# Half-array Gram matmuls, diagonal blocks by way of DRAM, and 24 one-hot lookups in a recommender tower

### What does this kernel compute?

```python
e = jnp.stack([tbl_0[ids[:, 0]], ..., tbl_38[ids[:, 38]]], axis=1)      # 512 x 39 x 16
x = e
outs = []
for W in (W0, W1):                                # W0: 128 x 39*39, W1: 128 x 128*39
    last = x.shape[1]
    inter = (x[:, :, None, :] * e[:, None, :, :]).reshape(B, last * F, D)
    x = jnp.einsum('bid,hi->bhd', inter, W)
    outs.append(x.sum(axis=-1))
z = jnp.concatenate(outs, axis=-1)
h = jnp.concatenate([z, dense_ctx], axis=1)
h = jnp.maximum(h @ W_top1 + b_top1, 0.0)
h = jnp.maximum(h @ W_top2 + b_top2, 0.0)
y = h @ W_top3
```

### Which lines change?

- Tiles 1 and 2 look up ten small tables each by one-hot matmul, not four; tile 3 keeps four. The 24 pieces go in three batches of eight. Their one-hot rows are built on ScalarE (Abs, then Relu) instead of VectorE.
- The split embeddings of a tile are stored to DRAM, and `e_diag` is loaded from there. `emb_rows` and `take_emb_rows` go.
- A Gram matmul over 128 rows and 320 columns becomes two over 64 rows and 160 columns, into two banks. ScalarE evicts two groups at once (640 elements per partition), and does so ahead of rounding the next product.
- The embeddings' split and transposed buffers change their layouts, constants load in another order, and the dense inputs are rounded later. Three matmuls on unused data (`keep_busy`) stand before tile 0's steps.

```diff
-LATE = 4
+LATE = [SMALL, NA, NA, 4]
+LATER = [(t, f) for t in range(1, TILES) for f in range(LATE[t])]
+BATCH = 8
+BATCHES = [LATER[i:i + BATCH] for i in range(0, len(LATER), BATCH)]
 ...
+        e_dram = nc.dram_tensor("e_dram", (TILES, P, D, SPLIT), F32, kind="Internal")
 ...
-        emb_split = sb("emb_split", [P, SPLIT, D])
-        embT = sb("embT", [SPLIT, P, D], F32R)
+        emb_split = sb("emb_split", [P, D, SPLIT])
+        embT = sb("embT", [SPLIT, P // HB, D, HB], F32R)
 ...
-        e_rows = sb("e_rows", [P, 2, NG, SPLIT])
-        e_diag = [sb(f"e_diag{i}", [P, NG, 2, GB, GF], F32R) for i in range(COLS)]
-        ones_sb = sb("ones_sb", [P, GB])
+        e_diag = [sb(f"e_diag{i}", [P, NG, HB, 2 * GF], F32R) for i in range(COLS)]
 ...
+                sp.wait_ge(emb_lo_done, count(tile, PARTS, PARTS))
+                sp.dma_start(e_dram[tile, :, :, :], emb_split[:, :, :]).then_inc(emb_stored, 16)
+                sp.wait_ge(emb_stored, 16 * (tile + 1))
+                if tile == 0:
+                    sp.wait_ge(diag_zero, COLS)
+                for c in range(COLS):
+                    if tile > 0:
+                        sp.wait_ge(g_done, count(tile, 2 * COLS, 2 * (c - COLS + 1)))
+                    for i in range(GB):
+                        half, k = divmod(i, HB)
+                        sample = tile * P + c * CB + i
+                        to = e_diag[c][slice(half * 64 + k, half * 64 + 64, HB), :, k, 0:SPLIT].bitcast(F32)
+                        rows = bass.AP(e_dram, sample * D * SPLIT, [[SPLIT, D], [GB * D * SPLIT, NG], [1, SPLIT]])
+                        sp.dma_start(to, rows).then_inc(diag_in[c], 16)
+
+            for t in range(TILES):
 ...
-            def emb_rows(tile, c):
-                t_turn(tile, ("tr", c))
-                for g in range(NG):
-                    b0 = (c % COLS) * CB + g * GB
-                    mm = nc.tensor.transpose(
-                        t_ps[:, g * SPLIT:(g + 1) * SPLIT],
-                        samples(b0, GB).bitcast(F32),
-                        ident_sb[0:SPLIT, 0:SPLIT])
-                mm.then_inc(t_full, 1)
 ...
-            def gram(tile, c, g):
-
-                if g == 0:
-                    if c != -3:
-                        pe.wait_ge(t_free, t_count(tile, ("xT", c)))
-
+            def gram(tile, c, h):
+
+                if h == 0:
+                    pe.wait_ge(t_free, t_count(tile - 1, ("xT", 1)) if c == -3 else t_count(tile, ("xT", c)))
                     pe.wait_ge(diag_in[c % COLS], count(tile, 16 * GB, 16 * GB if c >= 0 else 0))
-                if tile > 0 or g > 1:
-                    pe.wait_ge(g_taken, count(tile, SLOTS, NG * c + g - 1))
-                if tile > 0 and (c, g) == (0, 1):
+                if tile > 0 or h > 0:
+                    pe.wait_ge(g_taken, count(tile, 2 * COLS, 2 * c + h))
+                if tile > 0 and (c, h) == (0, 0):
                     pe.wait_ge(z_taken, 2 * tile)
-                o = gz_ps[g % 2][:, 0:GB * GF]
-                e_hi = e_diag[c % COLS][:, g, 0, :, :].rearrange("p b f -> p (b f)")
-                e_lo = e_diag[c % COLS][:, g, 1, :, :].rearrange("p b f -> p (b f)")
-                nc.tensor.matmul(o, x1T_hi[:, c % COLS, g, :], e_hi, start=True, stop=False)
-                nc.tensor.matmul(o, x1T_hi[:, c % COLS, g, :], e_lo, start=False, stop=False)
-                nc.tensor.matmul(o, x1T_lo[:, c % COLS, g, :], e_hi, start=False, stop=True).then_inc(g_done, 1)
+                for g in range(2 * h, 2 * h + 2):
+                    outs = [gz_pair[:, a, g % 2 * HB * GF:(g % 2 + 1) * HB * GF].rearrange("p (b f) -> p b f", f=GF)
+                            for a in range(2)]
+                    for a in range(2):
+                        rows = slice(64 * a, 64 * a + 64)
+                        nc.tensor.matmul(outs[a], x1T_hi[rows, c % COLS, g, :], e_diag[c % COLS][rows, g, :, 0:GF],
+                                         start=True, stop=False)
+                    for a in range(2):
+                        rows = slice(64 * a, 64 * a + 64)
+                        nc.tensor.matmul(outs[a], x1T_hi[rows, c % COLS, g, :],
+                                         e_diag[c % COLS][rows, g, :, GF:2 * GF], start=False, stop=False)
+                    for a in range(2):
+                        rows = slice(64 * a, 64 * a + 64)
+                        mm = nc.tensor.matmul(outs[a], x1T_lo[rows, c % COLS, g, :],
+                                              e_diag[c % COLS][rows, g, :, 0:GF], start=False, stop=True)
+                mm.then_inc(g_done, 1)
 ...
+            def spread_batch(i):
+
+                if i < 2:
+                    pe.wait_ge(picked_done, 3 + i)
+                else:
+                    pe.wait_ge(apart_done, i)
+                for k, (t, f) in enumerate(BATCHES[i]):
+                    mm = spread(f, KEYS_A, t * P, eighth(sel_ps[i > 0], k))
+                mm.then_inc(spread_done, 1)
+
+            def find_batch(i):
+
+                pe.wait_ge(hot_later_done, i + 1)
+                if i == 0:
+                    pe.wait_ge(picked_done, 1)
+                elif i == 2:
+                    pe.wait_ge(picked_done, 5)
+                for k, (_, f) in enumerate(BATCHES[i]):
+                    mm = find_a(hot_l[i][:, k * P:(k + 1) * P], f, eighth([gz_pair, sel_ps[0]][i % 2], k))
+                mm.then_inc(found_done, 1)
+
+            def keep_busy(times, n):
+
+                for _ in range(times):
+                    nc.tensor.matmul(sel_ps[1][:, 0, 0:n], small_a[0:KEYS_A, 0:P], small_a[0:KEYS_A, 0:n],
+                                     start=True, stop=True)
 ...
+            spread_batch(0)
+            spread_batch(1)
+            find_batch(0)
+            spread_batch(2)
+            find_batch(1)
+            find_batch(2)
+            keep_busy(2, 512)
 ...
-            def take_emb_rows(tile, c):
-                act.wait_ge(t_full, t_count(tile, ("tr", c)))
-
-                if tile > 0 or c > 1:
-                    act.wait_ge(diag_in[(c - 2) % COLS], count(tile, 16 * GB, 0 if c <= 1 else 16 * GB))
-                copy(e_rows[:, c % 2, :, :].rearrange("p n f -> p (n f)"), t_ps[:, 0:NG * SPLIT]).then_inc(t_free, 1)
 ...
-            def take_gram(tile, c, g):
-                act.wait_ge(g_done, count(tile, SLOTS, NG * c + g + 1))
-                if c == -4 and g == 0 and tile > 1:
+            def take_gram(tile, c, h):
+                act.wait_ge(g_done, count(tile, 2 * COLS, 2 * c + h + 1))
+                if c == -4 and h == 0 and tile > 1:
                     act.wait_ge(z_taken, 2 * (tile - 1))
-                b0 = (c % COLS) * CB + g * GB
-                copy(gram_sb[:, :, b0:b0 + GB].rearrange("p j b -> p b j"),
-                     gz_ps[g % 2][:, 0:GB * GF].rearrange("p (b j) -> p b j", b=GB)).then_inc(g_taken, 1)
+                b0 = (c % COLS) * CB + 2 * h * GB
+                copy(gram_sb[:, :, b0:b0 + 2 * GB].rearrange("p j (a b) -> p a b j", a=2),
+                     gz_pair[:, :, 0:GB * GF].rearrange("p a (b j) -> p a b j", j=GF)).then_inc(g_taken, 1)
 ...
+                        take_gram(tile, -4, 0)
+                    if n in (-2, -1):
+                        take_gram(tile, -3, n + 2)
+                    if 1 <= n < 5 and not first:
+                        take_gram(tile, (n - 1) // 2 - 2, (n - 1) % 2)
                     if n + 1 < 0 or not last:
                         products_hi(tile, n + 1)
-                    if n == BEGIN:
-                        for g in range(2):
-                            take_gram(tile, -4, g)
-                    if n in (-2, -1):
-                        for g in range(2):
-                            take_gram(tile, -3, 2 * (n + 2) + g)
-                    if 1 <= n < 5 and not first:
-                        for i in range(2 * n - 2, 2 * n):
-                            take_gram(tile, i // NG - 2, i % NG)
-                    if n == -4:
-                        take_emb_rows(tile, -1)
-                        if not last:
-                            for q in range(4):
-                                take_embT(tile, q)
+                    if n == -4 and not last:
 ...
+            def hot_batch(i):
+
+                n = len(BATCHES[i]) * P
+                source = sel_ps[i > 0][0:KEYS_A, :, :].rearrange("k a n -> k (a n)")
+                act.wait_ge(spread_done, 3 + i)
+                if i > 0:
+                    act.wait_ge(hot_later_done, i)
+                nc.scalar.activation(apart[:, 0:n], source[:, 0:n], ACT.Abs,
+                                     bias=marks_sb[0:KEYS_A, MARKS - 2:MARKS - 1]).then_inc(apart_done, 1)
+                act.wait_ge(apart_done, i + 1)
+                nc.scalar.activation(hot_l[i][:, 0:n], apart[:, 0:n], ACT.Relu, scale=-1.0,
+                                     bias=marks_sb[0:KEYS_A, MARKS - 1:MARKS]).then_inc(hot_later_done, 1)
 ...
+            def pick_batch(i):
+
```

(168 more changed lines are left out.)

129 lines of the change are left out of this document (58 added, 71 removed).

### What does the profiler show before the change?

The page is one execution under the profiler, slowest core; times in us unless marked ns, Lnnn a source line. Parts: engine busy times, 40 slices in busy tenths (PEclk is TensorE's granted clock), DMA queues, the critical chain, the costliest instruction groups (busy, mean ns, idle before and its releaser), DMA issues.

```text
span 267.6 us, 3691 instructions
## 1 busy us (share of the span) xinstructions
PE 228.8 (85%) x1306; PEld 196.1 (73%) x1306; DVE 181.8 (68%) x225; ACT 165.8 (62%) x260; POOL 137.2 (51%) x130
## 2 busy tenths in 40 slices
PE   1873457977948999999899999998999999879996
PEld 1853444755736788998777889876788998669994
DVE  3499958689824989767769985776988659552200
ACT  6922034564638889426998963389898157799122
POOL 4778778787777887787778778750000000000000
PEclk9996756899995999999999999999999999999999
DMA  6996000021121001111220021212001010210000
GB/s 185 272 369 210 6 10 7 5 30 19 21 31 23 12 5 21 18 18 19 28 35 9 8 29 11 27 15 32 8 0 23 4 25 0 33 19 0 2 0 0
DMA packets 25713, 10.63 MB, mean 40 GB/s; under 512 B 21880, under 2 KB 24536, under 8 KB 25487
## 3 DMA queue, kind: packets, MB, share of 16 engines
q1 hardware_dynamic: 21663, 9.36, 14.4%
q0 software_dynamic: 4032, 1.04, 4.3%
HBM read 7.82 MB, written 0.00 MB: 29 GB/s over the span
## 4 chain that ended last, share of the span: by engine, by line
POOL 51%; PE 23%; issue 15%; ACT 7%; DMA 2%; DVE 1%; POOLq 0%; ACTq 0%
POOL emb L350 51%; PE gz_ps L478 7%; ACT gram_sb L657 3%; PE x_ps L446 2%; PE x_ps L447 2%; PE x_ps L448 2%; PE sel_ps L427 1%; ACT prod_hi L657 1%; PE gz_ps L468 1%; ACT embT L657 1%; PE gz_ps L470 1%; PE gz_ps L469 1%; DMA emb<-tbl_dram,ids_sb 1%; DMA ids_sb<-ids_dram 1%; PE sel_ps L641 1%
## 5 line engine op out<-in xcount | busy, mean ns | idle before, releaser
L350 POOL DMA_INDIRECT emb<-tbl_dram,ids_sb x126 | 137.0, 1088 | 40.9 <-issue 38.1
L827 DVE TENSOR_TENSOR prod_lo<-prod,prod_hi 128x1024 fp32r<-128x1024 f32 x48 | 58.6, 1221 | 24.0 <-ACT prod_hi L657 23.6
L657 ACT ACTIVATE prod_hi<-prod 128x1024 fp32r<-128x1024 f32 x64 | 60.4, 946 | 17.4 <-DVE prod L853 16.6
L853 DVE TENSOR_TENSOR prod<-sel_ps,base_sb 128x1024 f32<-128x1024 f32 x48 | 58.4, 1219 | 9.8 <-PE sel_ps L427 7.6
L446 PE MATMUL x_ps<-prod_hi,w_hi 128*128 128x512 f32 x96 | 40.2, 419 | 5.0 <-DVE prod_lo L827 3.4
L657 ACT ACTIVATE gram_sb<-gz_ps 128x320 f32<-128x320 f32 x64 | 42.5, 772 | 2.6 <-PE gz_ps L470 2.6
L478 PEld LDWEIGHTS gz_ps<-gram_sb,w_sb 128*128 128x128 f32 x312 | 37.1, 192 | 2.7 <-ACT gram_sb L657 1.7
L447 PE MATMUL x_ps<-prod_lo,w_hi 128*128 128x512 f32 x96 | 38.8, 404 | 0.0
L448 PE MATMUL x_ps<-prod_hi,w_lo 128*128 128x512 f32 x96 | 38.3, 399 | 0.0
L478 PE MATMUL gz_ps<-gram_sb,w_sb 128*128 128x128 f32 x312 | 37.7, 276 | 0.5 <-ACT gram_sb L657 0.5
L427 PE MATMUL sel_ps<-embT,sel_r 78*128 78x512 f32 x96 | 33.2, 430 | 2.2 <-ACT embT L657 1.1
(11 more groups left out here) (120 smaller groups left out, 313.8 us busy)
## 6 DMA issues: line engine op xcount, KB each, us to landing
w_sb<-w_dram SPq DMA_DIRECT2D x1, 2496.0 KB, 15.9
e_diag<-e_rows SPq DMA_DIRECT2D x128, 19.5 KB
emb<-tbl_dram,ids_sb POOLq DMA_INDIRECT x126, 2.4
wt_sb<-wt_dram SPq DMA_DIRECT2D x2, 512.0 KB, 16.7
gram_sb<-tables_a_dram SPq DMA_DIRECT2D x1, 640.0 KB, 4.7
gram_sb<-tables_b_dram SPq DMA_DIRECT2D x1, 640.0 KB, 7.1
prod<-w0a_dram SPq DMA_DIRECT2D x1, 448.0 KB
prod<-w0b_dram SPq DMA_DIRECT2D x1, 448.0 KB
```

Source lines behind the costliest of these rows:

```text
L350: pool.indirect_dma_start(emb[:, tile, f * D:(f + 1) * D], None, tables[f], bass.IndirectOffsetOnAxis(ap=ids_sb[:, tile * F + f:tile * F + ...
L657: return nc.scalar.activation(o, i, ACT.Copy)
L827: return nc.vector.tensor_tensor(o, whole, hi, ALU.subtract)
L853: nc.vector.tensor_tensor(prod[:, s, :, :], sel_ps[s % 2][:, :, :], base, ALU.mult).then_inc(mult_done, 1)
```

### How fast was the old version?

| what | before |
| --- | --- |
| time, median of 3 (lowest to highest) | 268.52 us (267.01 to 269.11) |
| profiled execution: time, and its span | 269.44 us, 267.6 us |
| TensorE matmul busy | 228.8 us (85%) |
| VectorE busy | 181.8 us (68%) |
| ScalarE busy | 165.8 us (62%) |
| GpSimd busy | 137.2 us (51%) |
| indirect gathers on GpSimd | 126, 1088 ns each, 0.3 us between two |
| share of the chain that ended last | GpSimd 51%, TensorE 23%, issue 15%, ScalarE 7% |
| Gram eviction on ScalarE, 128x320 | 64, 772 ns each |
| eviction of `e_rows`, 128x312 | 16, 443 ns each |

### What happened to the run time?

Run time went up by 14.2%.

| what | before | after |
| --- | --- | --- |
| time, median | 268.07 us | 308.97 us (305.97 to 312.42) |
| ratio, 95% interval | 1 | 1.1416 [1.1355, 1.1476] |
| transposes of tiles 0, 1, 2, 3 start at (us) | 35.0, 81.5, 131.5, 180.5 | 47.0, 96.8, 155.1, 208.9 |
| from tile 3's transposes to the end of the span | 87.1 us | 101.1 us |
| mean granted TensorE clock, profiled execution | 0.949 | 0.851 |

The profiled execution after, 311.8 us, is one of the slower ones; every ratio in this document compares undisturbed executions, here of 306 us with a mean granted clock of 0.871 to 0.882. Slower by 14%, where 251 us, faster by 6.5%, was forecast.

A forecast was written before the change was run, and what follows sets the result against it. GpSimd's gathers and a nearly full TensorE were taken as almost level bounds. 267.6 - 16.6 - 4 = 247 us of span, about 249 us as timed, plus 2 us gave 251 us, range 244 to 260 us.

The forecast's parts named there:

- 12 gathers fewer bring the last tile 16.6 us earlier: GpSimd's gathers, 126 to 114 at 1.38 us each: the last lands at 163.1 us, 16.6 us earlier, if TensorE keeps up.
- TensorE falls from 48 to 43 us per tile: TensorE's work per tile: some 48 us falls to about 43 us, so it wants the last tile at about 161 us.
- up to 3.5 us per tile off for half arrays: Gram matmuls on TensorE: a tile's 48 take 7 us; split into overlapping halves, they save up to 3.5 us.
- 1.8 us for transposes: Embedding transposes on TensorE: four steps of 0.44 us per tile go away.
- shrink by 4 us for the same reasons: The 87.9 us behind the last tile's gate: another 4 us saved by the dropped transposes and half-array Gram matmuls.
- 2 us for the new order on ScalarE and the way through DRAM: 2 us added because ScalarE evicts Gram pairs ahead of rounding, and diagonal stores and loads pass through DRAM.
- the halves do not overlap, 278 us: Rival for Gram matmuls: 384 take 46 us against 29 us, kernel about 278 us; slower by over 1% given 0.05.

### Why was the prediction wrong?

The change made the kernel 14% slower, 38 us by the ratio, because TensorE was made to wait for ScalarE around every pair of Gram groups (two groups of eight samples that are now evicted together), and because the start was delayed by one load of constants. In runs that undid one thing after another:

| undone | ratio to before | worth |
| --- | --- | --- |
| nothing | 1.1416 | |
| load of the selector constants with 80 rows, not 79 | 1.1034 alone | 10 us |
| ScalarE rounds the product first, evicts the Gram pair second | 1.0918 alone | 13 us |
| both of these | 1.0532 | 24 us |
| and full-array Gram matmuls, still one pair of banks | 1.0378 | 4 us more |
| and two banks in turn, each evicted alone | 0.9903 | 13 us more |

The order and the single pair are the main cause: 26 us of the 41 us that came back. With the order changed, VectorE waited 49.4 us for rounded products; with it undone, 24.5 us, as in the kernel before (24.0 us). The order alone, put into the kernel before, cost 4.0%, 10.6 us.

- **Step: 12 gathers fewer bring the last tile 16.6 us earlier.** The forecast tied this to TensorE getting there too, and it did not. The gathers were done earlier: the last one started at 154.8 us, not 177.4 us. But tile 3 started at 208.9 us, not 163 us. Even with everything in the table undone it started at 181.2 us, against 180.5 us before, though the last gather was issued by 165.5 us. GpSimd and TensorE had been level; taking 16 us from one leaves the other. (The rows give 1.40 us per gather, 176.5 us over 126, not 1.38; that moves the sum by 0.2 us.)
- **Step: TensorE falls from 48 to 43 us per tile.** This is the step that failed. In the kernel after, tiles 1 to 3 started 58.3 and 53.8 us apart. The forecast took up to 3.5 us per tile off for half arrays and 1.8 us for transposes. The half arrays gave nothing: around two groups they take 1.15 us and the full arrays 1.11 us, and with the order undone and one pair kept, tiles 1 to 3 started 49.7 and 49.8 us apart with half arrays and 49.9 us apart with full ones. The transposes gave about what was forecast: with them gone, full arrays and two banks, a tile took 47.6 us, against 50.0 and 49.0 us before. What comes behind tile 3's start, forecast to shrink by 4 us for the same reasons, went from 87.1 to 101.1 us, and to 85.4 us with everything in the table undone. The Trainium skill, "TensorEngine Tiling (Array Packing)", section "Tiling Modes", says that different tiles run in parallel and that a change of the tiling mode drains TensorE; the trace is in line with both, with pairs of halves starting 0.11 us apart and a pause of 0.35 us in the weight loads on the way in. The forecast had named "the halves do not overlap, 278 us" as its way to be wrong; they do overlap, and the loss came another way.
- **Step: 2 us for the new order on ScalarE and the way through DRAM.** The place was right; the order alone was worth 13 us, over six times as much. The 2 us were not worked out from any row. The eviction waits for Gram matmuls that stand behind the present step on TensorE, the rounding waits for the eviction, and TensorE's next step waits for the rounding: a loop in which TensorE runs dry, at the place shown for 2.08 us. Its matmuls there then start 0.43 us apart instead of 0.23 us, because the granted clock fell from 1.00 to an average of 0.57 in the next 4 us, that is to 1.2 GHz for most of them, from 2.4. The wait is the first part of the cost: in the kernel before with this order alone, TensorE waited 15.8 us for VectorE's rests in place of 3.4 us, and the mean clock hardly moved (0.938 to 0.945, against 0.942 to 0.949). How the 13 us in the kernel after divide between waiting and clock was not separated.
- **Not in the forecast: one pair of banks.** Before, two groups took turns in two banks, and one was evicted while the other was computed. Evicting both at once saves an instruction, and leaves TensorE no bank to go on in: 13 us. TensorE's weight loads waited 9.9 us for the eviction with one pair, and 0.9 us with two banks in turn. Half arrays with a second pair of banks were not tried.
- **Not in the forecast: 79 rows.** The layout with a column of ones took the selectors, the constants that pick partner rows, from 78 to 79 rows. Their load landed 24.6 us after its issue; padded to 80 rows, 9.1 us. The Trainium skill, "DMA: Bandwidth & Descriptors", section "Why a DMA increments its semaphore by 16 and not by 1", says that a copy is spread over the largest number of engines up to 16 that divides its slowest dimension; worked out by that rule, an estimate, this makes 13, 1 and 16 engines for 78, 79 and 80 rows. The landing times of 79 and 80 rows agree in direction, but no record here names the engines.

Two things stay open. The first is why the clock stays at 0.50 for so long near the end while TensorE is shown busy: 13 us with half arrays, 4 us or more with full arrays and one pair, not at all with two banks in turn. A part of the 4 and of the 13 us in the last two rows of the table may be this clock, since between 75 and 240 us both forms with one pair ran at 1.00 throughout. The second is what the way through DRAM, the 24 lookups, the layouts and the matmuls on unused data are worth each: together with the saved gathers and transposes they make the 1% that is left.

### What carries over to other kernels?

Where three engines work in a ring, put the operation that the next step of the bound engine waits for ahead of everything that waits for the present step; slack on the engine in between does not pay for the wrong order. Before two evictions are joined into one, count the buffers that are left to compute into. Two resources that are level must both be relieved, and a gain on the bound one is to be priced by start-to-start times around the whole group, edges included.

### What did the runs show of the hardware?

- One row more made a load faster: 79 rows 24.6 us, 80 rows 9.1 us.
- TensorE's granted clock fell with an idle stretch of 2.08 us that the new order made (0.57 on average in the 4 us that follow, 1.00 in the 4 us before), and the mean clock of a whole run went from 0.949 to between 0.871 and 0.882.
- Matmuls on the two halves of the rows overlap: two of 160 columns every 0.11 us against one of 320 columns every 0.15 us, but a short group loses it again at its edges (1.15 us for two Gram groups, 1.11 us with full arrays).
- Two evictions joined into one left TensorE's weight loads waiting 9.9 us for banks, against 0.9 us with two banks in turn.
